# A new static order of the steps in a fused decoder-layer kernel

**Profile.** How to read it: one execution, slowest core, us unless ns; L and a number is a source line. 1 busy time by engine, 2 the same in 40 slices (tenths; PEclk the granted TensorE clock), 3 DMA queues, 4 the chain that set the end, 5 groups by cost and what they waited for, 6 DMA issues and landing times.

```text
span 684.7 us, 30431 instructions
## 1 busy us (share of the span) xinstructions
PE 648.0 (95%) x13133; PEld 457.3 (67%) x13133; DVE 539.5 (79%) x1483; ACT 440.0 (64%) x757; POOL 453.3 (66%) x501
## 2 busy tenths in 40 slices
PE   7999999999999999999999999999999999988664
PEld 5776767766767767666866767676766766656453
DVE  1656678887888888888887888788888889676887
ACT  3546565849487585948577584848668586848442
POOL 3133234877769586767778597777859687856553
PEclk9999999999999999999999999999999999999986
DMA  8101122253623644352442635362453433430410
GB/s 328 33 19 33 35 48 51 46 98 55 110 61 54 117 55 96 49 111 49 87 89 48 111 57 96 50 118 50 73 104 48 96 57 72 70 60 25 87 32 33
DMA packets 119849, 49.79 MB, mean 73 GB/s; under 512 B 110497, under 2 KB 110626, under 8 KB 119586
## 3 DMA queue, kind: packets, MB, share of 16 engines
q1 hardware_dynamic: 119714, 47.83, 35.2%
HBM read 16.88 MB, written 4.19 MB: 31 GB/s over the span
## 4 chain that ended last, share of the span: by engine, by line
PE 77%; POOL 7%; DMA 5%; DVE 4%; issue 3%; ACT 2%; SPq 1%; POOLq 0%; DVEq 0%; ACTq 0%
PE bank L319 14%; PE bank L309 7%; PE bank L336 7%; PE bank L431 4%; PE bank L416 4%; PE bank L389 4%; DMA cT<-cs 3%; PE bank L484 2%; PE bank L302 2%; PE bank L259 2%; PE bank L276 2%; PE bank L485 2%; PE bank L332 2%; PE bank L261 2%; PE bank L260 2%
## 5 line engine op out<-in xcount | busy, mean ns | idle before, releaser
L319 PEld LDWEIGHTS bank<-Mh,GT 128*32 128x32 f32 x4096 | 111.5, 110 | 24.7 <-issue 18.1
L319 PE MATMUL bank<-Mh,GT 128*32 128x128 f32 x4096 | 127.5, 274 | 0.4 <-issue 0.2
L864 DVE TENSOR_REDUCE mx<-bank 128x8 f32<-128x512 f32 x128 | 78.1, 682 | 12.4 <-PE bank L389 12.3
L1045 POOL TENSOR_TENSOR gall<-gall,lnr 128x512 f32<-128x512 f32 x56 | 71.2, 1282 | 19.8 <-DVE st L834 19.8
L815 DVE COPY GT<-bank 128x512 f32<-128x512 f32 x77 | 50.4, 687 | 35.0 <-PE bank L319 19.0
L635 ACT ACTIVATE PT<-bank 128x512 f32<-128x512 f32 x128 | 64.6, 623 | 15.9 <-PE bank L416 15.9
L1003 POOL TENSOR_TENSOR rstd<-ve,mhalf 128x4 f32<-128x4 f32 x64 | 66.4, 1038 | 5.3
L1050 POOL TENSOR_TENSOR gs<-gall,gs 128x512 f16<-128x512 f32 x56 | 64.1, 1165 | 4.3 <-ACT gs L678 4.3
L336 PE MATMUL bank<-Cb,qT 128*64 128x128 f32 x1024 | 66.8, 273 | 0.0
L309 PE MATMUL bank<-kp,xs 64*128 64x512 f32 x256 | 64.0, 616 | 0.0
L821 DVE COPY Cb<-bank 128x512 f32<-128x512 f32 x80 | 52.5, 672 | 8.2 <-PE bank L319 8.0
(11 more groups left out here) (183 smaller groups left out, 1668.1 us busy)
## 6 DMA issues: line engine op xcount, KB each, us to landing
xT<-in_xT SPq DMA_DIRECT2D x16, 256.0 KB, 3.0
xs<-in_x_nat SPq DMA_DIRECT2D x16, 256.0 KB, 3.3
cxT<-in_cxT SPq DMA_DIRECT2D x16, 256.0 KB, 3.9
out_y<-yo SPq DMA_DIRECT2D x16, 256.0 KB, 2.2
Qm<-in_Wvp SPq DMA_DIRECT2D x1, 1024.0 KB, 7.2
gT<-gs SPq DMA_TRANSPOSE x56, 3.3
gall<-in_Wff SPq DMA_DIRECT2D x1, 768.0 KB, 9.9
small<-in_small SPq DMA_DIRECT2D x1, 523.0 KB, 8.4
```

The lines of the kernel that those rows point to most:

```text
L319: m = e.matmul(bk[32 * j:32 * j + 32, tile(g_)], GT[b % 4][:, tile(hh, 32)], Mh[:, tile(hh)], start=True, stop=True)
L864: e.tensor_reduce(mx[s % 2][:, c0:c0 + 8], bank[uses["score", s, i][0]][:, :].rearrange("p (n k) -> p n k", k=64), AX.X, ALU.max).then_inc ...
L1045: e.tensor_tensor(g[t][:, :], g[t][:, :], lnr[:, :], ALU.mult).then_inc(s_gs, 1)
```

**Old kernel.**

| | us |
|---|---|
| time, median of 3 runs | 684.47 |
| lowest and highest run | 680.67, 686.53 |
| the profiled execution | 686.53 |
| its span | 684.7 |
| PE busy | 648.0 (95%) |
| DVE busy | 539.5 (79%) |
| POOL busy | 453.3 (66%) |
| ACT busy | 440.0 (64%) |
| mean granted PE clock | 0.982 of full |

**Task.**

```python
def reference(x, ctx, ...):
    # 1: linear attention, 16 heads of 64, 32 features
    q, k, v = x @ Wq + bq, x @ Wk + bk, x @ Wv + bv
    qp, kp = exp(q @ wq_feat), exp(k @ wk_feat)
    D_inv = 1 / (einsum('bnhf,bhf->bnh', qp, kp.sum(axis=1)) + 1e-6)
    context = einsum('bnhf,bnhd->bhfd', kp, v)
    a = einsum('bnhf,bhfd,bnh->bnhd', qp, context, D_inv)
    x = layernorm(x + a @ Wproj + bproj)
    # 2: softmax cross attention, 16 heads of 8, keys and values from ctx
    x = layernorm(x + softmax(Q @ K.T / sqrt(8)) @ V @ Wo + bo)
    # 3: ternary weights, hidden width 512
    h = layernorm(gelu(x @ absmean(W_fc))) * ln_w + ln_b
    return layernorm(x + h @ absmean(W_proj))
```

**Change tried.** All three order strings are replaced by others; no function is edited. The steps of each string are the same ones. In PERIOD, `pv0` moves from DVE to ACT, and of the `c` evictions `c3`, `c6`, `c7` are on ACT instead of `c0`, `c4`, `c7`. In HEAD and TAIL some `g`, `c`, `pv`, `ks` and `flip` evictions change sides too; a `flip+` is on ACT.

```diff
--- before.py
+++ after.py
@@ -31,26 +31,26 @@
 
 
 HEAD = """
-wb wk wq k0@0 small1 k1@0 zeros WkT k2@0 WqT split@0 k3@0 q0@0 q1@0 ks@0 g0+@0 g1+@0 loadx@0 mh0 mh1 Wvp g2+@0 g3+@0 bv q2@0 small2 kst@0 Wff nbeta
-q3@0 gam biasA g4+@0 g5@0 split@1 xb@0 loadc@0 g6@0 g7@0 c0+@0 dT@0 c1+@0 loadx@1 loadx@2 c2+@0 c3@0 xw c4@0 c5+@0 c6@0 c7+@0 bias2 bc0@0 bc1@0 bc2@0
-bc3@0 csplit@0 bias3 sbar
+small1 wb WkT wk wq k0@0 k1@0 WqT k2@0 k3@0 q0@0 loadx@0 q1@0 g0+@0 zeros Wvp g1@0 g2@0 g3@0 split@0 mh0 mh1 ks+@0 q2@0 small2 gam q3@0 nbeta kst@0
+bias2 g4+@0 g5+@0 split@1 Wff g6@0 g7+@0 c0+@0 c1+@0 c2+@0 c3+@0 c4+@0 bv dT@0 c5@0 c6@0 xb@0 c7+@0 bias3 loadx@1 biasA bc0@0 bc1@0 bc2@0 loadx@2
+loadc@0 bc3@0 csplit@0 sbar xw
 """
 PERIOD = """
-k0 k1 down0@4 down1@4 k2 score0@2 split@-1 loadc score1@2 o0@1 o1@1 o2@1 o3@1 rows@2 st1@1 g0+ g1+ g2+ g3 ap2@3 down2@4 k3 down3@4 ab2@3 q0 prob0@2
-prob1@2 st3@4 ap1@1 ap3@4 c0+ c1 pv0@2 x1s@1 ab1@1 ks gs0@3 c2 gs1@3 pv1@2 stat@3 up0@3 up1@3 up2@3 up3@3 q1 gh0@3 oturn0@2 cs0@2 kst q2 cs1@2 oturn1@2
-q3 g4 g5 g6 gs2@3 gl0@3 g7 gh1@3 qproj@1 gl1@3 kproj@1 c3 dT c4+ c5 c6 gs3@3 c7+ proj0@2 csplit proj1@2 vproj@1 xb gh2@3 st2@2 gl2@3 bc0 loadx@-2 gl3@3
-gh3@3 bc1 bc2 bc3
+k0 k1 down0@4 k2 down1@4 score0@2 score1@2 o0@1 o1@1 o2@1 o3@1 rows@2 xb g0+ g1+ st1@1 loadc g2+ g3 down2@4 ap2@3 down3@4 st3@4 ap1@1 q0 k3 ab2@3
+prob0@2 prob1@2 split@-1 c0 c1 ap3@4 pv0+@2 ks x1s@1 ab1@1 gs0@3 gs1@3 c2 pv1@2 up0@3 up1@3 up2@3 stat@3 up3@3 q1 oturn0@2 q2 oturn1@2 cs0@2 q3 kst g4
+g5 g6 g7 gh0@3 gh1@3 gs2@3 cs1@2 qproj@1 gl0@3 kproj@1 c3+ gl1@3 dT gs3@3 csplit c4 c5 c6+ c7+ gl2@3 proj0@2 proj1@2 st2@2 vproj@1 gh2@3 bc0 gh3@3 bc1
+bc2 bc3 gl3@3 loadx@-2
 """
 TAIL = """
-k0@1 k1@1 score0@3 ap2@4 k2@1 ab2@4 kproj@2 xb@1 score1@3 o0@2 o1@2 o2@2 o3@2 st1@2 rows@3 g0+@1 gs0@4 g1@1 down0@5 down1@5 down2@5 up0@4 up1@4 ap1@2
-down3@5 up2@4 up3@4 x1s@2 k3@1 stat@4 g2@1 g3@1 prob0@3 c0@1 gh0@4 gs1@4 c1@1 loadc@1 prob1@3 c2@1 qproj@2 ks+@1 gl0@4 pv0+@3 gs2@4 gh1@4 gs3@4 gl1@4
-pv1+@3 q0@1 cs0@3 kst@1 oturn0@3 q1@1 cs1@3 oturn1@3 gl2@4 ab1@2 csplit@1 gh2@4 down0@4 score0@2 gl3@4 score1@2 gh3@4 c3+@1 vproj@2 proj0@3 q2@1 q3@1
-proj1@3 st2@3 down1@4 rows@2 g4+@1 g5+@1 g6@1 ap2@3 g7+@1 c4@1 dT@1 c5@1 c6@1 down2@4 prob0@2 st3@5 bc0@1 bc1@1 bc2@1 bc3@1 ab2@3 c7@1 gs0@3 up0@3
-down3@4 up1@3 stat@3 ap3@5 up2@3 up3@3 kproj@1 o0@1 o1@1 o2@1 o3@1 st1@1 st3@4 vproj@1 pv0+@2 gs1@3 gh0@3 prob1@2 ap1@1 gs2@3 cs0@2 flip@1 oturn0@2
-gl0@3 qproj@1 pv1+@2 oturn1@2 score0@1 score1@1 down0@3 gh1@3 proj0@2 gl1@3 gl2@3 down1@3 gh2@3 cs1@2 gh3@3 gs3@3 rows@1 down2@3 proj1@2 gl3@3 prob0@1
-prob1@1 st2@2 ap2@2 ap3@4 ab2@2 down3@3 st3@3 flip3@2 pv0+@1 pv1@1 oturn0@1 up0@2 ab1@1 cs0@1 up1@2 oturn1@1 cs1@1 stat@2 ap3@3 up2@2 up3@2 proj0@1
-proj1@1 st2@1 turn0@2 turn1@2 turn2@2 ap2@1 turn3@2 flip3@1 down0@2 down1@2 down2@2 ab2@1 down3@2 st3@2 up0@1 up1@1 stat@1 up2@1 up3@1 turn0@1 turn1@1
-turn2@1 turn3@1 ap3@2 down0@1 down1@1 down2@1 down3@1 st3@1 ap3@1
+k0@1 loadc@1 k1@1 score0@3 ap2@4 g0+@1 g1+@1 k2@1 score1@3 down0@5 kproj@2 ab2@4 o0@2 o1@2 rows@3 o2@2 o3@2 st1@2 up0@4 up1@4 up2@4 up3@4 down1@5
+down2@5 k3@1 ap1@2 x1s@2 down3@5 gs0@4 prob0@3 prob1@3 stat@4 gh0@4 c0+@1 c1@1 pv0@3 gl0@4 g2@1 ab1@2 g3@1 qproj@2 gs1@4 ks+@1 gs2@4 pv1+@3 q0@1
+oturn0@3 gh1@4 cs0@3 cs1@3 gl1@4 q1@1 oturn1@3 score0@2 c2+@1 c3+@1 score1@2 g4@1 gl2@4 g5@1 gh2@4 q2@1 down0@4 proj0@3 rows@2 gh3@4 xb@1 proj1@3 q3@1
+gs3@4 kst@1 gl3@4 down1@4 st2@3 vproj@2 down2@4 c4+@1 ap2@3 prob0@2 prob1@2 dT@1 c5@1 pv0+@2 g6+@1 csplit@1 st3@5 g7+@1 bc0@1 ab2@3 bc1@1 gs0@3 gs1@3
+bc2@1 bc3@1 down3@4 up0@3 stat@3 up1@3 up2@3 oturn0@2 ap3@5 up3@3 c6+@1 pv1+@2 cs0@2 c7+@1 gh0@3 gh1@3 cs1@2 oturn1@2 o0@1 o1@1 o2@1 o3@1 gs2@3 st1@1
+st3@4 ap1@1 gl0@3 kproj@1 gl1@3 flip+@1 proj0@2 gs3@3 proj1@2 st2@2 ap3@4 qproj@1 ap2@2 gl2@3 gl3@3 score0@1 score1@1 gh2@3 flip3@2 down0@3 down1@3
+gh3@3 down2@3 ab1@1 ab2@2 rows@1 up0@2 up1@2 vproj@1 up2@2 down3@3 up3@2 st3@3 prob0@1 prob1@1 stat@2 pv0@1 oturn0@1 pv1+@1 ap3@3 oturn1@1 cs0@1 cs1@1
+proj0@1 proj1@1 st2@1 turn0@2 ab2@1 turn1@2 turn2@2 ap2@1 turn3@2 flip3@1 down0@2 down1@2 down2@2 down3@2 st3@2 up0@1 up1@1 up2@1 up3@1 stat@1 turn0@1
+turn1@1 turn2@1 turn3@1 ap3@2 down0@1 down1@1 down2@1 down3@1 st3@1 ap3@1
 """
```

**Effect.** The edit cost 1.5% of the run time.

| | before | after |
|---|---|---|
| time, median (4 runs each) | 684.28 us | 695.11 us |
| lowest to highest | 680.67 to 686.53 | 692.34 to 695.87 |
| profiled execution, its span | 686.53, 684.7 | 693.77, 692.0 |
| PE busy | 648.0 us | 649.6 us |
| span less PE busy | 36.7 us | 42.4 us |

The ratio is 1.0149, with a 95% interval of 1.01 to 1.0198: the new order is slower. In the two profiled executions the difference is 7.3 us (692.0 less 684.7), in the medians 10.8. The ratios leave out executions in a slower state; the medians take in all of them, of which one was in that state (691.80 us, with the new start and steady part and the old TAIL).

What follows compares the result with a forecast made beforehand. The prediction took the matmul engine to bound the kernel, busy 648.0 of 684.7 us. Its tail terms, 2.4 + 3.3 - 1.9 = 3.8 us slower, less about 1.8 absorbed, led to 686.5 us, range 677 to 697.

Steps and rivals of the forecast that it cites:

- the matmul engine bounds the kernel and the steady part has nothing to win or lose: Whole kernel and PERIOD: PE busy 648.0 of 684.7 us, idling only 16 of 560 us from 85 to 645 us.
- the wait before `flip` would grow by 2.4 us and the one before `score` by 3.3: Last group in TAIL: only `kproj` left ahead of `flip`, nothing between `qproj` and `score`; 2.4 and 3.3 us more idle.
- `up` and `vproj` ahead of `prob` would win back 1.9 us: Last group in TAIL: `up` of the group before and `vproj` fill the 1.9 us wait of `prob` for the DMA.
- the 12.1 us from `prob` to `proj` would stay: Last group in TAIL: the time from `prob` to `proj` is latency, 12.1 us before, and stays.
- about 1.8 us would be absorbed: TAIL sum: about 1.8 us taken off the 3.8 us loss for waits that the new stalls absorb.
- The sum: TAIL: 2.4 + 3.3 - 1.9 = 3.8 us slower, less about 1.8 us for absorbed waits.
- The way to the other side: PERIOD: closes most small gaps in 14 rounds, 0.7 us each, taking off 10 us; faster by over 1% had chance 0.16.

**Why the prediction was right about the side and short on the size.**

The new order of the steps made the kernel slower, 695.11 us against 684.28, ratio 1.0149 (1.01 to 1.0198). The main cause is the new TAIL: with the new TAIL alone the kernel took 692.66 us, ratio 1.0137 (1.0088 to 1.0185), with the new start and steady part and the old TAIL 685.78 us, ratio 1.002 (0.9985 to 1.0055). Within TAIL the runs point to five blocks of the group before the last (`pv0`, `prob1`, `oturn0`, `pv1`, `oturn1`, some 4.8 us of matmuls). They now run ahead of the last group's `o` blocks, where the matmul engine is full, and no longer behind them, where it waits for that group's layer norm and projections. Two runs bear on it. Moved ahead in the old TAIL, together with `vproj`, they made the kernel 693.44 us, ratio 1.0167 (1.0118 to 1.0217). In a kernel with the new TAIL up to the last `o` and the old order behind it, putting them back behind the `o` (and `kproj` ahead of it) took the time from 690.46 to 687.57 us and the ratio from 1.0111 to 1.0049 (1.0023 to 1.0074). That is a little more than half of that kernel's loss; where the rest comes from no run shows. In the traces, one of each kernel, it took 82.3 to 84.7 us from the last `bc` of PERIOD to the last group's `prob` in the four kernels that have the blocks ahead, and 75.6 to 77.4 us in the three that have them behind.

- **That the matmul engine bounds the kernel and the steady part has nothing to win or lose: right.** Up to the end of PERIOD it idled 10.9 us before and 11.7 after, and the last round of PERIOD ended at 566.46 and 567.48 us.
- **That the wait before `flip` would grow by 2.4 us and the one before `score` by 3.3, which makes 5.7 us slower: right on the two waits, wrong as a cost.** They grew from 1.16 to 3.46 us and from 0.42 to 3.77. But the time from `qproj` to `score` had not been filled but for 0.4: the engine had also stood idle for 0.84 us ahead of `oturn1`. All its idle time from the last `o` to `score` grew by 4.4 us. The latencies themselves stayed, 4.2 us from the last `o` to `flip` and 3.7 to 3.8 from `qproj` to `score` (3.4 to 3.5 us from the last `o` to `flip` in the three kernels that mix the two orders). Seen from the chain, the stretch was as long as before (12.0 against 11.7 us) and started late: the last `o` ended 3.8 us later, counted from the end of PERIOD, as the blocks that used to fill the stretch now ran before it. Idle time gained behind a point and lateness at that point are one cost seen twice, and must be counted once.
- **That `up` and `vproj` ahead of `prob` would win back 1.9 us: this step failed.** The wait for the DMA did vanish, but the time from `rows` to `prob` grew from 3.2 to 3.9 us. The transfer was issued 1.0 us after `rows` had started and not 0.7, and the blocks put there kept the engine to 650.50 us, by my estimate 0.4 us after the data had come (issue at 647.60 plus the 2.46 us from issue to `prob` of the kernel before). The engine's idle time from `score` to `prob` fell by 2.6 us, and behind `prob`, where those blocks were now missing, it grew by 2.4. Filling a wait brings something only if the fill fits and something later gets shorter by it; the stretch behind `prob` took 41.5 us against 40.8.
- **That the 12.1 us from `prob` to `proj` would stay: not told apart.** It was 13.4 us in the kernel after, but 12.3 with the new TAIL alone, and 12.2 to 13.6 over all seven traces.
- **That about 1.8 us would be absorbed: this step failed too.** No row spoke for it. In its place came a term that the sum had at nothing, the granted clock: after the 3.77 us of idle time the same 64 `score` matmuls took 3.66 us and not 1.99, the row maxima could start 1.9 us after `score` and not 1.1, and `rows` came 0.8 us later. 1.2 and 2.4 GHz are the two levels. The mean clock from `score` to `prob` was 0.84 of full and not 1.00; it was 0.84 and 0.74 also in two kernels whose `score` ran in 1.99 us, so the reading rests on the duration of `score` and not on this mean. The Trainium skill, in "TensorE: Matmul & The Clock Gate", Part 1, says that the slow clock is the default and activity of the engine releases it; the trace agrees: `score` ran in 1.99 us where other blocks had run right before it, with 0.42 us of idle between, and in 3.3 to 3.7 us in all four kernels that had 3.8 to 3.9 us of idle time there.
- **The sum.** I had 3.8 us less 1.8, about 2; the traces show 7.3 from start to end (6.3 of it behind PERIOD), the medians 10.8. The engine's idle time did grow by 5.7 us (36.7 to 42.4), the same figure as 2.4 + 3.3, but by luck: it is 0.8 up to the end of PERIOD, then 0.7, 4.4, -2.6 and 2.4 in the four stretches of the tail. The other 1.6 us are busy time of the same matmuls, which ranged from 644.4 to 651.0 us over the seven traces. So 695.11 us lay within the range of 677 to 697, near its upper end, with a change of 10.8 us where 2 were forecast, and the likeliest outcome was named wrongly: I gave 0.56 to a time within 1% and 0.28 to one more than 1% slower, which is what happened.
- **The way to the other side**, that a better steady part takes off 10 us, did not occur: with the new start and steady part and the old end the interval is 0.9985 to 1.0055.

That the matmul engine cannot let a waiting step be overtaken is what makes the place of a block count. The Trainium skill, in "PSUM — Partial Sum Buffer", Engine vs sequencer instructions, says that its matmuls start and complete in program order; the timelines agree, as PE stood idle for 3.77 us before `score` while `vproj`, which needed nothing of the last group's first norm, stood further down the list.

Open: the difference between 7.3 us (one trace each) and 10.8 us (medians), and the 0.49% that is left with the blocks put back, although the tail of that trace is shorter than before. Part of both may be which executions were traced: that of the kernel before was the slowest of its four (686.53 us), that of the kernel with the blocks put back the fastest of its ten (683.45 us). Not tested apart are what else the first part of the new TAIL changes, such as more `g` and `c` evictions of the last group on ACT, and the places of `kproj` and `vproj`. Five of the kernels share the start and the steady part, and their traces reach its end at 562.96 to 566.46 us, so a single trace cannot tell of 3 us.

**What to carry to other kernels.**

In a pipeline that keeps one engine full, independent work of the earlier groups is the fill for the last group's latency chain, and every block of it that runs before the chain starts delays the chain by about its length and leaves about as much of the chain's waits empty, which is one loss and not two. Read a new static order at its end first: find the last step of each long wait of the last group, and sum what independent work still stands behind it. Filling a wait brings something only where the fill is no longer than the wait and the work behind it ends sooner.

**What the runs showed of the hardware.**

- The matmuls behind a long idle gap ran slower, so the gap delayed the chain by more than its length. The same 64 matmuls took 1.99 us in the three kernels with 0.42 us of idle time right before them, and 3.66, 3.72, 3.32 and 3.72 us in the four with 3.8 to 3.9 us. The DVE instruction that reads their first bank started 1.1 us after them in the three, and 1.9 to 2.0 us after them in the four.
- Behind the start of the last `prob`, five kernels run the same 356 matmuls in the same order. Their busy time went from 22.59 us at a mean granted clock of 0.89 to 28.48 us at 0.66, and the stretch took 38.9 to 42.4 us.
- Identical instructions up to the end of PERIOD took 562.96 to 566.46 us in five single traces, a spread of 3.5 us, or half of what the change did in the traces. Cutting the traces at the same event took it out: from there to the end the two classes were 117.1 to 118.2 us (blocks behind the last `o`) and 123.6 to 124.6 us (ahead of it).
